# One matrix product and six one-row transfers for a group's split maxima, in place of four transposes and two three-row transfers

**Profile.** The page is one execution under the profiler, slowest core; times in us unless marked ns, Lnnn a source line. Parts: engine busy times, 40 slices in busy tenths (PEclk is TensorE's granted clock), DMA queues, the critical chain, the costliest instruction groups (busy, mean ns, idle before and its releaser), DMA issues.

```text
span 233.1 us, 5956 instructions
## 1 busy us (share of the span) xinstructions
PE 204.6 (88%) x1730; PEld 105.4 (45%) x1730; DVE 203.1 (87%) x779; ACT 143.1 (61%) x255; POOL 106.1 (46%) x204
## 2 busy tenths in 40 slices
PE   0699998778957999999899989999999999999993
PEld 0568848355411333333343333433334344479663
DVE  5899999798899989999999999999999989937611
ACT  2264472533445868787868878688787796840540
POOL 3543646371746567456343454345433686403000
PEclk9999999999985569999999999999999999999999
DMA  6652200656823102522421122022200022202411
GB/s 189 167 176 94 90 0 0 226 169 189 283 85 137 58 17 69 186 73 90 140 58 47 38 69 70 2 70 68 70 2 2 1 93 96 90 3 54 127 48 45
DMA packets 21055, 20.33 MB, mean 87 GB/s; under 512 B 2086, under 2 KB 19884, under 8 KB 21036
## 3 DMA queue, kind: packets, MB, share of 16 engines
q1 hardware_dynamic: 20208, 19.57, 26.9%
q10 hardware_dynamic: 828, 0.53, 0.8%
HBM read 12.52 MB, written 7.37 MB: 85 GB/s over the span
## 4 chain that ended last, share of the span: by engine, by line
PE 69%; DVE 15%; DMA 5%; issue 4%; ACT 3%; SPq 2%; POOL 1%; ACTq 0%; POOLq 0%; DVEq 0%
PE PS L897 18%; PE PS L839 12%; PE PS L793 10%; PE PS L775 9%; PE PS L863 7%; DVE PS L1131 6%; PE PS L763 2%; DVE xn L1040 2%; DMA x_sb<-in_L_attn_x 2%; DVE nmax L1131 2%; ACT PT L685 2%; PE PS L907 2%; PE PS L922 2%; PE PS L881 2%; DMA k_rows<-kp 1%
## 5 line engine op out<-in xcount | busy, mean ns | idle before, releaser
L1131 DVE CUSTOM_DVE_ANT_0 PS<-PS,causal 128x512 f32<-128x512 f32 (+3 forms) x256 | 115.8, 526 | 3.6 <-PE PS L839 3.5
L685 ACT ACTIVATE PT<-PS 128x512 f32<-128x512 f32 x160 | 85.7, 596 | 18.1 <-PE PS L863 17.3
L839 PE MATMUL PS<-kb,qb 48*128 48x384 bf16 (+3 forms) x256 | 56.8, 322 | 7.0 <-DVE nmax L1131 5.1
L573 POOL TENSOR_SCALAR_AFFINE_SELECT PT<-PT 128x512 f32<-128x512 f32 x64 | 39.8, 639 | 49.7 <-ACT PT L685 49.7
L863 PE MATMUL PS<-qb,kb 51*128 51x128 bf16 (+3 forms) x256 | 55.6, 316 | 2.7 <-ACT PT L685 2.7
L897 PE MATMUL PS<-PT,v_st 128*32 128x256 f32 (+2 forms) x640 | 51.5, 399 | 0.0
L839 PEld LDWEIGHTS PS<-kb,qb 48*128 48x128 bf16 x256 | 18.2, 96 | 45.6 <-DVE nmax L1131 32.0
L1131 DVE DVE_READ_ACCUMULATOR2_ANT nmax<- 128x1 f32 x256 | 35.4, 138 | 0.0
L793 PEld LDWEIGHTS PS<-w2e,hT 128*128 128x128 f32 x256 | 29.9, 192 | 2.6 <-issue 1.9
L793 PE MATMUL PS<-w2e,hT 128*128 128x128 f32 x256 | 30.6, 275 | 0.0
L498 POOL TENSOR_TENSOR rstd<-var_eps,mhalf 128x4 f32<-128x4 f32 x12 | 12.3, 1028 | 39.5 <-DVE var_eps L1030 39.5
(11 more groups left out here) (82 smaller groups left out, 196.3 us busy)
## 6 DMA issues: line engine op xcount, KB each, us to landing
even_bc<-even_rows SPq DMA_DIRECT2D x8, 512.0 KB, 3.6
qb<-q_rows SPq DMA_DIRECT2D x32, 96.0 KB, 2.2
kb<-k_rows SPq DMA_DIRECT2D x32, 96.0 KB, 2.3
q_rows<-qp SPq DMA_DIRECT2D x4, 384.0 KB, 2.9
k_rows<-kp SPq DMA_DIRECT2D x4, 384.0 KB, 2.9
x_sb<-in_L_attn_x SPq DMA_DIRECT2D x4, 256.0 KB, 5.5
q_rows<-qp SPq DMA_DIRECT2D x4, 256.0 KB, 3.1
k_rows<-kp SPq DMA_DIRECT2D x4, 256.0 KB, 3.2
```

Source lines behind the costliest of these rows:

```text
L573: pool.affine_select(out=part, in_=part, compare_op=ALU.is_ge, fill=0.0, base=0, pattern=[[0, 4], [1, P]], channel_multiplier=-1).then_inc ...
L685: act.activation(PT[:, j % 2, c * 512:(c + 1) * 512], e_bank(j, c), ACT.Exp).then_inc(exp_done, 1)
L839: return pe.matmul(dst, rows_of(qb, hh, j, ROWS)[:, i * P:w], rows_of(kb, hh, j, ROWS)[:, 0:w])
L1131: return dve.tensor_tensor_reduce(out=src, in0=src, in1=causal[:, T - src.shape[1]:T], scale=-1.0, scalar=-NEG, op0=ALU.add, op1=ALU.min, ...
```

**Old kernel.**

| | before |
|---|---|
| median of 3 runs | 235.71 us (235.1 to 237.01) |
| the profiled execution's own time | 234.79 us |
| its span | 233.1 us |
| PE busy | 204.6 us, 88% |
| DVE busy | 203.1 us, 87% |
| ACT busy | 143.1 us, 61% |
| POOL busy | 106.1 us, 46% |
| chain that ended last, by engine | PE 69%, DVE 15%, DMA 5%, issue 4%, ACT 3%, SPq 2% |
| mean granted TensorE clock | 0.962 of full speed |

**Computes.**

```python
x = x + 0.5 * ffn(layernorm(x))
x = x + attention(layernorm(x))
x = x + 0.5 * ffn(layernorm(x))

# attention(x), hd = 8
q, k, v = split(x @ w_attn + b_attn)               # by head: [4, 16, 512, 8]
attn = einsum('bhqd,bhkd->bhqk', q, k) / sqrt(hd)
attn = softmax(where(causal, attn, -inf))          # over the keys
y = einsum('bhqk,bhkd->bhqd', attn, v)
out = y @ w_proj + b_proj
```

**Patch.**

`nmax` and its split are laid out so that all 48 values of a query row (two halves of the partitions, three terms, two heads, four query tiles) are contiguous. One matrix product of these 48 columns with the bf16 identity turns all of them, into 48 rows of 128 fp32 values, where four transposes gave 12 rows of 512 bf16 values. ScalarE copies 48 x 128. Each of the six rows of `qb` is then put together from eight rows of 128 values by a transfer of its own; before, each of two transfers wrote three rows of `qb` from six rows of 512.

```diff
--- before.py
+++ after.py
@@ -121,10 +121,10 @@
         kb = sb("kb", [P, QUADS, 2, T], BF16)
         v_st = sb("v_st", [P, 2, NT, 4, 32])
         PT = sb("PT", [P, 2, E_CHUNKS * 512])
-        nmax = sb("nmax", [P, 2, NT, 4])
-        nmax_r = sb("nmax_r", [P, NT, 4])
-        nmax_p = sb("nmax_p", [P, NT, 2, 3, 2], BF16)
-        nmaxT = sb("nmaxT", [12, 2, T], BF16)
+        nmax = sb("nmax", [P, 2, 4, NT])
+        nmax_r = sb("nmax_r", [P, 2, 2 * NT])
+        nmax_p = sb("nmax_p", [P, 2, 3, 2 * NT], BF16)
+        nmaxT = sb("nmaxT", [12 * NT, 2, P], BF16)
         yT_raw = sb("yT_raw", [P, T])
         rden = sb("rden", [P, NT, 8])
         y_all = sb("y_all", [P, NT, C])
@@ -428,8 +428,11 @@
 
                 sp.wait_ge(mT_ok, 4 * b + j + 1)
                 for g in range(2):
-                    sp.dma_start(qb[HALF * g + ROWS:HALF * g + ROWS + 3, j, :, :], nmaxT[6 * g:6 * g + 6, j % 2, :]
-                                 ).then_inc(m_in[j], 16)
+                    for m in range(3):
+                        row = HALF * g + ROWS + m
+                        src = 2 * NT * (3 * g + m)
+                        sp.dma_start(qb[row:row + 1, j, :, :].rearrange("m s (i q) -> m (s i) q", q=P),
+                                     nmaxT[src:src + 2 * NT, j % 2, :]).then_inc(m_in[j], 16)
 
             for b in range(B):
                 spread_even(0, b)
@@ -542,17 +545,17 @@
             def split_max(b, j):
 
                 t = 4 * b + j
-                nm = nmax[:, j % 2, :, :].rearrange("p i (g s) -> p i g s", g=2)
+                nm = nmax[:, j % 2, :, :].rearrange("p (g s) i -> p g (s i)", g=2)
                 need(pool, mT_done, t)
                 hold(pool, s_max, S_CHUNKS * (t + 1))
-                pool.tensor_copy(nmax_p[:, :, :, 0, :], nm).then_inc(m_split, 1)
+                pool.tensor_copy(nmax_p[:, :, 0, :], nm).then_inc(m_split, 1)
                 pool.wait_ge(m_split, 4 * t + 1)
-                pool.tensor_tensor(nmax_r[:, :, :].rearrange("p i (g s) -> p i g s", g=2), nm, nmax_p[:, :, :, 0, :], ALU.subtract).then_inc(m_split, 1)
+                pool.tensor_tensor(nmax_r[:, :, :], nm, nmax_p[:, :, 0, :], ALU.subtract).then_inc(m_split, 1)
                 hold(pool, m_split, 4 * t + 2)
-                pool.tensor_copy(nmax_p[:, :, :, 1, :], nmax_r[:, :, :].rearrange("p i (g s) -> p i g s", g=2)).then_inc(m_split, 1)
+                pool.tensor_copy(nmax_p[:, :, 1, :], nmax_r[:, :, :]).then_inc(m_split, 1)
                 pool.wait_ge(m_split, 4 * t + 3)
-                pool.tensor_tensor(nmax_p[:, :, :, 2, :], nmax_r[:, :, :].rearrange("p i (g s) -> p i g s", g=2), nmax_p[:, :, :, 1, :],
-                                   ALU.subtract).then_inc(m_split, 1)
+                pool.tensor_tensor(nmax_p[:, :, 2, :], nmax_r[:, :, :], nmax_p[:, :, 1, :], ALU.subtract
+                                   ).then_inc(m_split, 1)
 
             def stage_v(b, j):
 
@@ -689,9 +692,9 @@
                 act.wait_ge(mT_done, 4 * b + j + 1)
                 at = back(b, j, 2)
                 if at:
-                    act.wait_ge(m_in[at[1]], 32 * (at[0] + 1))
-                bank = ring_bank(b, j, "M").bitcast(BF16)
-                act.activation(nmaxT[:, j % 2, :], bank[0:12, 0:T], ACT.Copy).then_inc(mT_ok, 1)
+                    act.wait_ge(m_in[at[1]], 96 * (at[0] + 1))
+                bank = ring_bank(b, j, "M")
+                act.activation(nmaxT[:, j % 2, :], bank[0:12 * NT, 0:P], ACT.Copy).then_inc(mT_ok, 1)
 
             def y_out(b, j):
 
@@ -853,7 +856,7 @@
                     b2, j2 = e_at
                     t = 4 * b2 + j2
                     if c == 0:
-                        pe.wait_ge(m_in[j2], 32 * (b2 + 1))
+                        pe.wait_ge(m_in[j2], 96 * (b2 + 1))
 
                     need(pe, exp_done, E_CHUNKS * t + c - (1 if j2 % 2 == 0 and c < 2 else 2))
 
@@ -876,11 +879,9 @@
             def max_transposes(b, j):
                 t = 4 * b + j
                 pe.wait_ge(m_split, 4 * (t + 1))
-                bank = take_bank(b, j, "M").bitcast(BF16)
-                for i in range(NT):
-                    last = pe.transpose(bank[0:12, i * P:(i + 1) * P],
-                                        nmax_p[:, i, :, :, :].rearrange("p g m s -> p (g m s)"), ident_b[:, :])
-                last.then_inc(mT_done, 1)
+                bank = take_bank(b, j, "M")
+                pe.matmul(bank[0:12 * NT, 0:P], nmax_p[:, :, :, :].rearrange("p g m r -> p (g m r)"), ident_b[:, :]
+                             ).then_inc(mT_done, 1)
 
             def pv(b, j, n):
 
@@ -1130,7 +1131,7 @@
 
                     return dve.tensor_tensor_reduce(
                         out=src, in0=src, in1=causal[:, T - src.shape[1]:T], scale=-1.0, scalar=-NEG, op0=ALU.add,
-                        op1=ALU.min, accum_out=nmax[:, j % 2, i, h % 2 * 2 + h // 2:h % 2 * 2 + h // 2 + 1])
+                        op1=ALU.min, accum_out=nmax[:, j % 2, h % 2 * 2 + h // 2, i:i + 1])
                 if c < 4:
                     last = top(3, c, bank)
                 elif c < 8:
```

**After the run.** Run time went up by 10.2%.

| | before | after |
|---|---|---|
| median | 236.09 us (235.1 to 237.01, 4 runs) | 260.76 us (258.55 to 263.11, 4 runs) |
| the profiled execution's own time | 234.79 us | 260.42 us |
| its span | 233.1 us | 258.7 us |
| PE / DVE / ACT busy | 204.6 / 203.1 / 143.1 us | 213.0 / 206.2 / 139.8 us |
| mean granted TensorE clock | 0.962 | 0.901 |

The kernel is slower: ratio 1.1018, 95% interval 1.0954 to 1.1082. A ratio here leaves out runs more than 1.5% above the fastest of the same kernel (in the table that of 263.11 us), so it can lie a little under the quotient of the medians. Of the 25.6 us of span, 21.7 lie between the first and the last turning (138.3 us instead of 116.6, 15 steps), and 4.0 behind the last one.

The account below looks back on a forecast made before the run. TensorE and VectorE were taken as both nearly full in the attention. A 1.8 us wait, less 0.6 absorbed and 0.15 saved, left about 1.0 us a step, 15 us over some 15 steps: 250.5 us, range 238 to 263.

Parts of the forecast that it names:

- The main cause: SyncE, between copy and first E product: six issues for two, 3.9 us in place of 1.48, rows 2.0 us later.
- The issue time: SyncE's issue of one row from SBUF: taken as 0.65 us, between 0.71 or 0.63 from SBUF and 0.33 from DRAM.
- The landing: Rows reaching qb before the first E product: assumed 1.8 us after the last issue began, at most 2.0.
- The wait: TensorE, working in order, stands before the first E product for about 1.8 us in each step.
- idle that would be absorbed: TensorE's present idle, waiting for maxima and exponentials, takes up about 0.6 us of the new wait.
- saved work: TensorE: four transposes of 0.38 us together become one product, worth about 0.15 us a step.
- The copy's saved 0.3 us: ScalarE's copy after the turning falls from 0.59 us to an estimated 0.25; turning and copy together 0.5 us shorter.
- The queue itself: SyncE's queue does not fill up: 3.9 us of issues beside 1.7 us of loads in a step of about 9.
- The way to the other side: Single-row issues cost 0.35 to 0.4 us, rows come in time, 16 saved transposes give about 234 us; faster: chance 0.06.
- The slack in the prediction: Before the first E product, rows landed 0.2 us before TensorE would have to wait for them.

**Why the prediction was right in direction and mechanism, and short in size.**

It forecast 250.5 us (238 to 263) and slower; 260.76 was measured, near the upper end. (Its own sum, 235.7 and 15, gives 250.7.)

In what follows, a step is one group of four heads in the attention, the turning is TensorE's product that lays a group's maxima along the free axis, and an E product is one that forms the scores again and needs the rows with these maxima.

**The main cause** was named: SyncE issues transfers one after another, some 0.63 us each, on the short way from the turning to the first E product. With that alone undone, the new layout kept and two transfers in place of six, the kernel took 235.83 us (ratio 0.9995 to the kernel before); with that alone done, the old layout and six transfers, 257.08 us (1.0944). The layout, the 256-byte pieces and the 48 rows have no part in it that could be seen.

**The issue time** was guessed at 0.65 us from neighbouring lines and was 0.628, with gaps 4.0 us for six. The landing was put at 1.8 us after the last issue began; it was 1.8 (0.63 of issue and 1.18 behind it). The wait was forecast at 1.8 us in each step; TensorE's products waited 24.1 us for the rows in 14 places, 1.7 each.

**The step that failed is the size of what is left of that wait in the time**: the prediction took off 0.6 us of idle that would be absorbed and 0.15 us of saved work, left 1.0 us a step, and got 15 us. Measured from the first turning to the last, 1.45 us a step were left (9.22 instead of 7.77), 21.7 us in 15 steps, and 4.0 us came behind the last turning. Split by what TensorE did in this stretch, its idle time grew by 15.8 us (from 8.3 to 24.1), 1.05 a step, which is close to the wait less the absorbed idle of the forecast. Missing from the sum are 5.9 us in which TensorE was busy longer, where it had counted on 2.3 us less, and the 4.0 us at the end.

- The slower products. The new layout with two transfers does the same products in the same stretch in 107.3 us of busy time, at a granted clock of 0.93; with six transfers they take 114.2 us, at 0.84. With seven unused products put just ahead of TensorE's wait for the rows, which kept the clock higher, the whole kernel took 256.07 us instead of 260.76 (by the ratios some 4.2 us less). So of the 25 us at least some 4, by these medians, come from the lower clock. The prediction counted none of it. How much more it is was not separated: with the six issues shared between SyncE and ScalarE the same products took 110.5 us at 0.92, so not all of the 6.9 us need be the clock.
- The saved work counts for nothing that can be told. With two transfers and the new layout the attention took the same 116.6 us as before, and VectorE is busy 114 of them, so it is VectorE that most likely sets the step. The copy's saved 0.3 us did shorten the way of the rows, and that part holds.
- 4.0 us came behind the last turning, where the prediction had no term of its own. The last group's way from its turning to its first E product is 2.0 us longer (5.78 us instead of 3.83), and the granted clock in the 18 us behind the last turning was 0.81 instead of 1.00. With the seven unused products that way was as long, the clock there was 1.00, and only 1.2 us of the 4.0 were left; so here too the clock seems to be the larger part. The same queue then issues the rows for the second feed-forward network: its next transfer started 5.0 us after the last turning instead of 2.5, and VectorE waited 3.1 us for those rows where it had waited 0.4. How much of these 3.1 us reached the end was not tested.

**The queue itself** was said not to fill up. In nearly all steps that held. Once in the profiled execution it did not: SyncE was still busy with loads of q and k rows when a copy ended at 124.78 us, and the first of the six started at 126.37, 1.6 us later; in the kernel before, the same step was held up 0.6 us.

**The way to the other side** (issues of 0.35 to 0.4 us, and 234 us from the saved work) was wrong in both parts: no issue of these rows took under 0.56 us, and the saved work (48 transposes fewer, not 16) yields nothing that can be told even with no wait at all.

The slack in the prediction, 0.2 us for TensorE's own wait, was not all of the slack there is. With four transfers the rows came about 4.5 us after the turning in most steps, TensorE's products waited 5.2 us for them in all, and the kernel was the same (ratio 1.003, 0.997 to 1.009). So here TensorE could lose some half a microsecond in most steps at no cost that can be told, and could not lose 1.7 us in each.

**What to carry to other kernels.**

When a transfer is split, price it by what the issuing queue spends on each piece and by how far the last of them is from the work that waits for it; the bytes and the length of the pieces may not matter at all. Saved work on engines that do not set the step was worth nothing here, so look for the busiest engine in the stage before you credit it. A new wait on TensorE can cost more than the idle time it adds, as the products around it can slow down with the granted clock; and moving issues to another engine only helps if that engine has the time free at that moment.

**What the runs showed of the hardware.**

- The issue of a transfer from SBUF by SyncE cost 0.56 us for one row from two pieces, 0.63 for one row from eight, and 0.71 for three rows from either 6 or 24 pieces: nearly all of it is paid once for each transfer.
- In the steps where the first E product waited for the rows alone, it started 1.1 to 1.2 us after the last of six or four issues ended, the same for 256-byte pieces and for pieces of 1,024 bytes.
- With TensorE idle 1.4 to 2.6 us before a product once in most steps of about 9 us, the granted clock lay between 0.66 and 1.00 in slices of 10 us, where the kernel before had 1.00.
- Nearly the same idle time in shorter pauses did not do this: from 100 to 190 us TensorE was idle 15.0 us, mostly in pauses of 1.4 to 2.6 us, at a clock of 0.89 with six issues on one queue, and 16.0 us, in pauses of at most 1.25 us, at 1.00 with three issues on each of two queues.
- The issue of a row by ScalarE took 0.63 us, as by SyncE (0.65 in the same run), and ScalarE computed nothing meanwhile.
